# Expert routing and the merging of expert matrices moved into the cross-attention stage of a decoder layer

## What was changed

`route_and_merge` is gone. In its place:

- The low-rank products for W1 and W3 (sixteen, `low_rank`) run on TensorE at the start of cross-attention and ScalarE copies them into the matrices' place. The matrices are loaded in sixteen pieces of 512 KB, and VectorE adds one piece twice per chunk (`merge`).
- VectorE chooses the experts of chunk n - 2 during chunk n, TensorE ranks its rows, and VectorE computes each row's place in a buffer `sorted` that has a fixed region for each expert and choice. GpSimd scatters the rows there, each with its token number in a 257th column.
- Behind the last chunk VectorE makes small tables (`tabulate`) of which rows of `sorted` belong to each tile. W2 is loaded, and its low-rank products are added, in part by TensorE through a multiplication with the identity (`low_rank2`).
- To make room, the matrices and the working tiles of cross-attention share memory. `x1m`, `xT`, `qT` and `x2` have one buffer and not two, and `pT` holds three groups of heads and not four.
- The experts gather from `sorted` by `row_of`, four tiles ahead and not two, and VectorE makes each tile's `place_of` column from the gathered token numbers.

```diff
@@ cross_block and what it calls @@
+def low_pairs():
+
+    return [(w, k, q, i) for w in range(2) for k in range(KT) for q in range(2) for i in range(2)]
+def w2_pairs():
+
+    return [(q, i, m) for q in range(2) for i in range(2) for m in range(2)]
+W2_BANK = (0, 1, 1, 1, 1, 1, 1, 0)
+W2_ADDED = (0, 6, 7)
+def choose(nc, step, ro, c):
+    t = slice(c * TT, (c + 1) * TT)
+    logits, hot, before = ro["logits"][:, t, :], ro["hot"], ro["before"]
+    equal, key, rest, best = ro["equal"], ro["key"], ro["rest"], ro["best"]
+    values = logits
+    for n in range(2):
+        top = ro["top"][:, n, t]
+        step(nc.vector.tensor_reduce(top, values, AXX, ALU.max))
+        step(nc.vector.tensor_tensor(equal[:, :, :], values, top.unsqueeze(2).to_broadcast([P, TT, E_]), ALU.is_equal))
+        step(nc.vector.scalar_tensor_tensor(out=key[:, :, :], in0=equal[:, :, :], scalar=1.0 / 16,
+                                            in1=ro["order"][:, :].unsqueeze(1).to_broadcast([P, TT, E_]),
+                                            op0=ALU.add, op1=ALU.mult))
+        step(nc.vector.tensor_reduce(best[:, :], key[:, :, :], AXX, ALU.max))
+        step(nc.vector.tensor_tensor(equal[:, :, :], key[:, :, :], best[:, :].unsqueeze(2).to_broadcast([P, TT, E_]),
+                                     ALU.is_equal))
+        step(nc.vector.tensor_copy(hot[:, t, n, :], equal[:, :, :]))
+        if n == 0:
+            step(nc.vector.scalar_tensor_tensor(out=rest[:, :, :], in0=equal[:, :, :], scalar=-3e38, in1=logits,
+                                                op0=ALU.mult, op1=ALU.add))
+            values = rest[:, :, :]
+    for tile in range(c * TT, (c + 1) * TT):
+        last = nc.vector.tensor_tensor(before[:, tile + 1, :], before[:, tile, :],
+                                       hot[:, tile, :, :].rearrange("p n e -> p (n e)"), ALU.add)
+        if tile + 1 < (c + 1) * TT:
+            step(last)
+    return last
+def rank(nc, ro, ps, c):
+    t = slice(c * TT, (c + 1) * TT)
+    nc.tensor.matmul(ps[:, 0:TT * RANKS], ro["tri"][:, :], ro["hot"][:, t, :, :].rearrange("p t n e -> p (t n e)"),
+                     start=True, stop=False)
+    return nc.tensor.matmul(ps[:, 0:TT * RANKS], ro["ones"][:, :], ro["before"][:, t, :].rearrange("p t m -> p (t m)"),
+                            start=False, stop=True)
+def find_places(nc, release, step, ro, ps, c):
+    t = slice(c * TT, (c + 1) * TT)
+    spread, place = ro["spread"], ro["place"]
+    release(nc.vector.tensor_tensor(spread[:, :, :], ps[:, 0:TT * RANKS].rearrange("p (t m) -> p t m", m=RANKS),
+                                    ro["region"][:, :].unsqueeze(1).to_broadcast([P, TT, RANKS]), ALU.add))
+    step(nc.vector.tensor_tensor(spread[:, :, :], spread[:, :, :], ro["hot"][:, t, :, :].rearrange("p t n e -> p t (n e)"),
+                                 ALU.mult))
+    step(nc.vector.tensor_reduce(place[:, :], spread[:, :, :].rearrange("p t (n e) -> p (t n) e", e=E_), AXX, ALU.add))
+    return nc.vector.tensor_copy(ro["place_u"][:, t, :].rearrange("p t n -> p (t n)"), place[:, :])
+def tabulate(nc, release, step, ro, ps, scratch):
+    space = CrossSpace(scratch)
+    passed, part = space.take(P, NT, E_ - 1), space.take(P, NT, E_ - 1)
+    sums = [space.take(P, NT) for _ in range(4)]
+    second, valid = sums[1], sums[2]
+    counts, both, count_i, tiles = ro["counts"], ro["both"], ro["count_i"], ro["tiles"]
+    jumps, gaps, number, dummy = ro["jumps"], ro["gaps"], ro["number"], ro["dummy"]
+    release(nc.vector.tensor_copy(counts[:, :, :].rearrange("p n e -> p (n e)"), ps[:, TT * RANKS:TT * RANKS + RANKS]))
...
+    step(nc.vector.tensor_tensor(passed, ro["slots"][:, :].unsqueeze(2).to_broadcast([P, NT, E_ - 1]),
+                                 ends[:, 0:E_ - 1].unsqueeze(1).to_broadcast([P, NT, E_ - 1]), ALU.is_ge))
+    step(nc.vector.tensor_reduce(sums[0], passed, AXX, ALU.add))
+    step(nc.vector.tensor_copy(ro["tile_expert"][:, :], sums[0][0:1, :]))
+    for n in range(4):
+        step(nc.vector.tensor_tensor(part, passed, gaps[:, n, :].unsqueeze(1).to_broadcast([P, NT, E_ - 1]), ALU.mult))
+        step(nc.vector.tensor_reduce(sums[n], part, AXX, ALU.add))
...
+def scatter_rows(nc, io, ro, x2_all, c, done):
+    for tile in range(c * TT, (c + 1) * TT):
+        for n in range(2):
+            nc.gpsimd.indirect_dma_start(out=io["sorted"],
+                                         out_offset=bass.IndirectOffsetOnAxis(ro["place_u"][:, tile, n:n + 1], 0),
+                                         in_=x2_all[:, tile, 0:ROW].bitcast(I32), in_offset=None).then_inc(done[n], 16)
@@ cross_block, sync @@
+            for n, name in enumerate(("factors1", "factors3")):
+                sp.dma_start(f13[n], io[name].rearrange("q p c -> p q c")).then_inc(f13_loaded, 16)
...
+            load_routing_constants(sp, io, ro, consts_loaded)
+            sp.dma_start(io["sorted"][2 * E_ * T:2 * E_ * T + 2 * P, :], io["dummies"]).then_inc(dummies_stored, 16)
+            load_piece(0)
...
+                if n >= 3:
+                    load_piece(2 * n - 4)
+                load_piece(2 * n - 3)
...
+            for e in range(5):
+                load_bias(e)
+            load_piece(15)
+            sp.wait_ge(l_filled, LOW + PAIRS * NCH)
+            load_bias(5)
+            sp.wait_ge(att_filled, ATT * (NCH - 1) + HG)
+            sp.dma_start(w2[:, 0:6, :, :], io["w2T"][0:6].rearrange("e (k p) c -> p e k c", p=P)).then_inc(w2_loaded, 16)
+            sp.wait_ge(att_filled, ATT * NCH)
+            sp.dma_start(w2[:, 6:E_, :, :], io["w2T"][6:E_].rearrange("e (k p) c -> p e k c", p=P)).then_inc(w2_loaded, 16)
@@ cross_block, tensor @@
+            def low_rank(u):
+                w, k, q, i = low_pairs()[u]
+                if u == 0:
+                    pe.wait_ge(f13_loaded, 32)
+                if u >= 2:
+                    pe.wait_ge(exp_done, u - 1)
+                for r in range(2):
+                    rows = slice(32 * (2 * i + r), 32 * (2 * i + r) + 32)
+                    last = nc.tensor.matmul(ps_l[u % 2][:, r, :], f13[w][rows, q, k * P:(k + 1) * P], f13[w][rows, q, D:3 * D],
+                                            start=True, stop=True)
+                last.then_inc(l_filled, 1)
+            def low_rank2(u):
+                q, i, m = w2_pairs()[u]
+                into = ps_l[W2_BANK[u]]
+                if u == 0:
+                    pe.wait_ge(f2_loaded, 16)
+                    pe.wait_ge(exp_done, LOW + PAIRS * NCH)
+                elif u == 7:
+                    pe.wait_ge(w2_added, 1)
+                elif u >= 2:
+                    pe.wait_ge(w2_copied, u - 1)
+                alone = u in W2_ADDED
+                if not alone:
+                    pe.wait_ge(w2_loaded, 32)
+                    for r in range(2):
+                        nc.tensor.matmul(into[:, r, :], ident[:, :],
+                                         w2[:, 4 * q + 2 * i + r, 2 * m:2 * m + 2, :].rearrange("p m c -> p (m c)"),
+                                         start=True, stop=False)
+                for mm in range(2):
+                    for r in range(2):
+                        rows = slice(32 * (2 * i + r), 32 * (2 * i + r) + 32)
+                        a = (2 * m + mm) * P
+                        last = nc.tensor.matmul(into[:, r, mm * D:(mm + 1) * D], f2[rows, q, a:a + P], f2[rows, q, 2 * D:3 * D],
+                                                start=alone, stop=alone or mm == 1)
+                last.then_inc(w2_filled, 1)
...
             project(0, 0)
             project(0, 1)
+            for u in range(10):
+                low_rank(u)
             turn_x1(0)
+            low_rank(10)
+            low_rank(11)
             queries(0)
+            for u in range(12, LOW):
+                low_rank(u)
             for n in range(NCH):
...
+            low_rank2(0)
             turn_x2(NCH - 1)
+            ranks(NCH - 2)
             gate(NCH - 1)
+            low_rank2(1)
+            ranks(NCH - 1)
+            for u in range(2, 8):
+                low_rank2(u)
             pe.wait_ge(verdict, 1)
@@ cross_block, scalar @@
                 act.wait_ge(l_filled, use + 1)
+                if group >= GROUPS:
+                    freed = group - GROUPS
+                    act.wait_ge(att_filled, ATT * (freed // HG) + OH + freed % HG + 1)
+                first = HPG * (group % GROUPS) + head % HPG
+                nc.scalar.activation(pT[:, first:first + 3:2, :], ps_l[use % 2][:NK, :, :], ACT.Exp,
+                                     bias=neg_shift[:NK, 0:1], scale=HD ** -0.5).then_inc(exp_done, 1)
+            def copy_low(u):
+                w, k, q, i = low_pairs()[u]
+                act.wait_ge(l_filled, u + 1)
+                nc.scalar.activation(w13[w][:, 4 * q + 2 * i:4 * q + 2 * i + 2, k, :], ps_l[u % 2][:, :, :], ACT.Copy
+                                     ).then_inc(exp_done, 1)
@@ cross_block, vector @@
```

(113 more changed lines are left out.)

599 lines of the change are left out of this document (286 added, 313 removed).

## The computation

```
x = layernorm(x + self_attention(x))         # 4 x 1024 tokens, D = 256, 16 heads, bias by distance
x = layernorm(x + cross_attention(x, ctx))   # 77 context rows, masked
x = layernorm(x + moe(x))

def moe(x):                                  # E = 8 experts, K = 2, HID = 512, R = 16
    scores = softmax(x @ Wg.T)
    weights, indices = top_k(scores, 2);  weights /= weights.sum(-1)
    h1 = x @ (W1 + B1 @ A1).T + b1           # per expert; low-rank terms merged into W by the kernel
    h3 = x @ (W3 + B3 @ A3).T + b3
    y  = (silu(h1) * h3) @ (W2 + B2 @ A2).T + b2
    return sum of the two chosen y, by their weights
```

## Where the time went without the edit

| stretch, us | what runs | PE | DVE | ACT | POOL | granted clock | GB/s |
|---|---|---|---|---|---|---|---|
| 780 to 800 | cross-attention | 19.80 | 11.10 | 12.65 | 5.49 | 0.99 | 74 |
| 820 to 840 | cross-attention | 19.80 | 8.15 | 10.52 | 8.60 | 0.91 | 0 |
| 880 to 890 | last chunk's norm and gates | 5.77 | 3.54 | 1.19 | 1.21 | 0.50 | 0 |
| 890 to 900 | between stages | 0.17 | 0.31 | 1.28 | 3.98 | 0.50 | 25 |
| 910 to 920 | routing | 0.00 | 9.17 | 0.00 | 0.58 | 0.50 | 329 |
| 930 to 940 | one-hot rounds | 9.39 | 5.32 | 0.00 | 3.24 | 0.50 | 377 |
| 960 to 970 | merging | 10.00 | 7.98 | 0.00 | 0.00 | 1.00 | 19 |
| 1400 to 1420 | experts | 18.34 | 7.45 | 5.04 | 3.89 | 1.00 | 25 |

### One profiled run, no edit

One profiled execution on the slowest core, in us unless ns is written; L12 is line 12 of the kernel. 1 busy time (PEld: TensorE's weight loads), 2 busy tenths in 40 slices (PEclk: granted clock), 3 DMA queues, 4 the chain that ended last, 5 costly groups with the idle time before them and its releaser, 6 DMA issues. The chain is left out here.

```text
span 1475.2 us, 19316 instructions
## 1 busy us (share of the span) xinstructions
PE 1354.6 (92%) x6462; PEld 621.9 (42%) x6462; DVE 856.6 (58%) x1244; ACT 811.4 (55%) x991; POOL 662.8 (45%) x461
## 2 busy tenths in 40 slices
PE   8987999999999999976999972998999999999966
PEld 3533222222222222213555541854666666666645
DVE  3534788888888888862454544582344343343326
ACT  4544899999999999972565630002222222222236
POOL 2222677777777777753434311202333333333313
PEclk9998899999999999997999985599999999999988
DMA  6598345574495544423222006902111111111137
GB/s 212 162 351 242 138 81 88 90 229 66 65 243 85 85 75 70 69 69 101 74 66 63 1 0 198 389 27 65 47 45 45 47 46 44 47 48 43 47 124 236
DMA packets 107238, 155.72 MB, mean 106 GB/s; under 512 B 27649, under 2 KB 72102, under 8 KB 106598
## 3 DMA queue, kind: packets, MB, share of 16 engines
q1 hardware_dynamic: 100208, 135.79, 35.1%
q0 software_dynamic: 6816, 18.62, 4.0%
q10 hardware_dynamic: 118, 0.05, 0.0%
HBM read 110.65 MB, written 43.78 MB: 105 GB/s over the span
## 5 line engine op out<-in xcount | busy, mean ns | idle before, releaser
L669 DVE TENSOR_TENSOR sa_probs<-sa_sum,sa_strips 128x1024 f32<-128x1024 f32 x352 | 413.4, 1219 | 74.3 <-PE sa_sum L624 70.2
L711 POOL TENSOR_TENSOR sa_probs<-sa_probs,sa_factors 128x1024 f32<-128x1024 f32 x160 | 381.1, 2382 | 134.5 <-ACT sa_probs L687 134.5
L693 ACT ACTIVATE sa_probs<-sa_probs 128x1024 f32<-128x1024 f32 (+1 forms) x256 | 341.2, 1374 | 0.3 <-DVE sa_probs L669 0.3
L638 PE MATMUL sa_o<-sa_probs,sa_v 128*17 128x512 f32 x2048 | 270.6, 600 | 1.1 <-POOL sa_probs L711 0.6
L1985 PE MATMUL xp_ps_h<-w,arena 128*128 x568 | 257.2, 596 | 1.2 <-ACT arena L2039 1.1
L2039 ACT ACTIVATE arena<-xp_ps_x 128x256 f32<-128x256 f32 x71 | 27.2, 383 | 375.7 <-PE xp_ps_x L1977 375.7
L624 PE MATMUL sa_sum<-sa_q,sa_k 97*128 97x512 bf16 x704 | 199.2, 387 | 6.2 <-PEq L127 4.4
L2078 DVE TENSOR_TENSOR arena<-xp_ps_h,ffn_b 128x1024 f32<-128x1024 f32 x71 | 87.0, 1225 | 195.1 <-PE xp_ps_h L1985 195.1
L687 ACT ACTIVATE sa_probs<-sa_factor 128x1024 f32<-128x1024 f32 x160 | 163.2, 1020 | 29.3 <-PE sa_factor L624 29.3
L624 PEld LDWEIGHTS sa_sum<-sa_q,sa_k 97*128 97x128 bf16 x704 | 48.5, 98 | 251.6 <-DVE sa_probs L669 195.5
L1985 PEld LDWEIGHTS xp_ps_h<-w,arena 128*128 128x128 f32 x568 | 108.3, 191 | 108.5 <-issue 104.9
(11 more groups left out here) (223 smaller groups left out, 1443.5 us busy)
## 6 DMA issues: line engine op xcount, KB each, us to landing
sa_q<-qstack SPq DMA_DIRECT2D x96, 128.0 KB
sa_k<-kstack SPq DMA_DIRECT2D x96, 128.0 KB
sa_strips<-line SPq DMA_DIRECT2D x3, 3840.0 KB, 15.7
oT<-sa_o_out SPq DMA_DIRECT2D x32, 256.0 KB, 2.3
co_y<-y_places SPq DMA_DIRECT2D x16, 512.0 KB, 8.8
kstack<-qp_parts SPq DMA_DIRECT2D x48, 128.0 KB, 3.7
qstack<-qp_parts SPq DMA_DIRECT2D x48, 128.0 KB
sa_factors<-factor_line SPq DMA_DIRECT2D x3, 1920.0 KB, 19.8
```

Source lines behind the costliest of these rows:

```text
L638: last = nc.tensor.matmul(ps_o[n % 2][32 * h:32 * h + VW, :], v[m % 2][:, jt, VW * h:VW * (h + 1)], probs[s % RING][:, h, :], start=(jt == ...
L669: nc.vector.tensor_tensor(probs[s % RING][:, 2 * half:2 * half + 2, :], ps_sum[sums_before(s, half) % 2][:, :, :], strips[hg % 2][:, 2 * h ...
L693: nc.scalar.activation(probs[s % RING][:, 0:heads, :], probs[s % RING][:, 0:heads, :], ACT.Exp, scale=0.25).then_inc(exp_done, 1)
L711: nc.gpsimd.tensor_tensor(probs[s % RING][:, 2:4, :], probs[s % RING][:, 2:4, :], factors[hg % 2][:, :, c1 - CH:c1][:, :, ::-1], ALU.mult) ...
```

## A guess before measuring

The prediction put the 111 us gap before the first expert tile on the path, with the experts behind it bound by TensorE. Minus 60 for the gap plus 13 in cross-attention gave minus 47: 1432 us, in 1417 to 1450.

## On the chip

New time over old: 0.9659, so faster.

The changed kernel takes 1426.08 us, the median of four runs (1420.86 to 1436.72), against 1478.26 us for the kernel before (1474.98 to 1479.94). The ratio is 0.9659, with a 95% interval of 0.9594 to 0.9724: 52 us less. The profiled execution took 1421.66 us; the median lies between two runs near 1421 us and two above 1430 us.

What follows compares the result with a forecast made beforehand.

Steps and rivals of the forecast that it cites:

- The cause: Between cross-attention's end and the first expert tile: 111 us without useful TensorE work lie on the path; shortening moves the end equally.
- The length of what stays: Gap before the first expert tile: 40 us on TensorE plus 11 us for block change and first gather, 51 in place of 111.
- TensorE's W2 steps: Behind the last chunk: six steps of about 6 us at the lower clock, a 1.1 us copy each, ending last.
- Minus 60: Gap between cross-attention and the first expert tile: it shrinks from 111 to 51 us, saving 60 us.
- VectorE's chain: Behind the last chunk: one choice 4 us, placing 2, tables 14, three additions of 1.2 us each, near 25 us.
- TensorE's 40 us: Behind the last chunk: six W2 steps at the lower clock with their copies in one bank, near 40 us.
- The start of cross-attention: First part of cross-attention: sixteen low-rank steps, each paced by a copy of 1.1 us, charged at 7 us.
- idle 8.6 us: Start of cross-attention: ten of sixteen low-rank steps fit partly in 8.6 us in which TensorE is idle.
- Seven chunks with choices, additions and scatters: Cross-attention: additions, choices and shared buffers stretch seven chunks by perhaps 0.8 us each, 6 us; most VectorE work hides.
- plus 13: Cross-attention gets longer by 13 us: 7 us at its start and 6 us over seven chunks.

## Looking back

### Why the prediction was right, and which terms were mis-sized

The forecast was 1432 us, in 1417 to 1450, and 1426 us was measured. The cause was right; three terms of the sum were off, and what made the old stage long was only half seen. The steps, one by one:

**The cause.** The prediction said that the stretch between the last gates and the first expert tile lies on the path, that little useful work is in it, and that shortening it moves the end by as much. That held. The main cause of the gain is that this stretch fell from 111.4 us to 38.2 us in the profiled executions; all other stretches together grew by 17.9 us.

**What made that stretch long.** The prediction priced computing: rounds of one-hot matmuls, then merging. It put at nothing the 20 MB of transfers (token rows, three matrices, biases) that ran beside them: the row tables were ready at 953.8 us, W2 had landed at 951.8 and the biases landed at about 959.7. Leaving the one-hot rounds out of the old kernel changed nothing (ratio 1.0008): VectorE then waited 31.5 us for W2, and the little that it gained went into a merging that was 4.5 us longer, in part at half clock. Leaving the merging out as well gave 1446.2 us, and the stage ended with the biases' transfer. Only with the transfers of W1 and W3 gone too did the old kernel reach 1422.3 us, in the region of the changed one. So leaving out the inverse permutation was not worth anything by itself, and the change gains as much as it does because it takes computing and loading out of the stretch together. By the Trainium skill's page "DMA: Bandwidth & Descriptors", section "Specifications", one core gets about 358 GB/s from its memory. The trace doesn't keep to it, and the measured rate decides here: in steps of 5 us from 905 to 950 us the old kernel moved 326 to 398 GB/s, on both sides of the page's figure, and 8 MB less saved 21.8 us, which is 385 GB/s.

**The length of what stays: 51 us said, 38.2 us measured.** The prediction let TensorE's W2 steps end last, at the lower clock, with 6 us a step and 1.1 us for the copy. TensorE did end last. At half clock a step took 6.92 us and the stretch 51.4 us, in a run of the changed kernel without the first low-rank steps. In the profiled execution of the changed kernel the clock rose to full 2.9 us behind the last gates, and a step took 4.17 us. So the mechanism was right and the clock was not. "Minus 60" should have been minus 73 us when the clock returns and minus 60 when it doesn't. The steps were not six full ones, as the prediction had it, but five and two short ones without copy, which comes to nearly the same.

**VectorE's chain, said to be 25 us.** The choice took 3.7 us, the placing 1.0, the tables 13.9 (911.7 to 925.6) and three additions 3.7, together 22.3 us. The sizes were right. The prediction set this chain well below TensorE's 40 us; at full clock the two are closer. With the W2 steps left out VectorE ended 20.9 us behind the last gates, and with them 27.2 us, and the whole stretch fell only from 38.2 to 34.5 us.

**The start of cross-attention: 7 us said, 15.0 us measured.** This term was mis-sized most: its price of the steps was in the right region, and what it left out was the loading. It let ten of sixteen low-rank steps fit partly in an idle 8.6 us. They did: with all sixteen left out the transposes behind the first ten started only 1.8 us earlier. Leaving all sixteen out gave back 9.0 us of the first chunk (62.6 to 53.6 us). That price hangs on the clock as well. In the run without the W2 steps, which kept all sixteen of these, the granted clock of this chunk was 0.91 and not 0.78, and the chunk took 57.3 us, only 3.6 us more than without them. The other 6 us are, as far as the traces show, transfers: 1.5 MB of factors stand ahead of the second chunk's inputs in the queue, so GpSimd's scaling starts 3.4 us later, and an addition waits 5.4 us for its 512 KB, of which I estimate that 2.2 us count. No run moved these transfers, so this last part is argued from one trace.

**Seven chunks with choices, additions and scatters: 6 us said, 1.3 us measured.** VectorE's busy time there rose from 81.5 to 123.0 us and GpSimd's from 57.9 to 110.8 us, and the seven chunks took 166.7 us for 165.4. But the clock was 0.94 after and 0.92 before. At an equal clock of 0.91 the chunks took 169.8 us in the changed kernel without the first low-rank steps, and 165.9 us in the old kernel without the rounds. So at an equal clock the price is nearer 4 us, by this one pair. From one execution to the next the seven chunks move by as much: in four profiled executions with the old chunks they took 165.4 to 168.9 us at a clock of 0.92 to 0.89, and in four with the new chunks 163.4 to 169.8 us at 0.96 to 0.91. VectorE's and GpSimd's idle time did hide most of the work.

**The sum.** Minus 60 plus 13 was said. Minus 73.2, plus 17.4 in cross-attention, minus 1.0 ahead of it and plus 1.5 behind the first expert tile were measured. The saving and the cost were both put too small and made up for each other in part, so that the forecast lies so near the median is partly luck. The median of 1426 us is itself the middle between runs of 1421 and 1430 us.

### What to carry to other kernels

When a stage computes and loads side by side, leave the computing out of it before pricing a change: here 34 us of dependent work were worth nothing by themselves, as the loading beside them ended as late. Engines that are half idle in a long stage bound by TensorE are a good place for both, and what costs most is the start: 15.0 of the 17.4 us that cross-attention grew by lie in its first chunk, where the added work and its loads stand ahead of the chunk's own. Where TensorE works in short bursts behind a lull, price the stretch at both clocks.

### What the runs showed of the hardware that I had not expected

The changed kernel's four runs spread over 15.9 us, four of the old one over 5.0 us and thirteen of it, on another occasion, over 10.6 us. With their mean granted clocks the four runs of the changed kernel are 1420.86 us (0.956), 1421.66 (0.956), 1430.49 (0.950) and 1436.72 (0.945). The same program behind the last gates took 38.2 us at a granted clock of 0.77 and 51.4 us at 0.50, a difference of 13.2 us. The program ahead of it was the same. In the first execution TensorE had worked without a pause from 902.6 us when the clock rose at 909; in the second it worked without one from 899.4 to 908.8 us, and the clock stayed at half to the end of the steps. The kernel of the second execution, the changed one without the sixteen first steps, ran six times, four times in 1412.8 to 1418.3 us and twice in 1432.1 and 1432.3 us; the execution of 51.4 us is one of these two, and 13.2 us less would put it at 1418.9. That the changed kernel's runs of 1430 and 1437 us lost their time in this stretch is inferred, as neither was profiled; the first chunk, 57.3 or 62.6 us by its clock, can have a part in it. Four idle matmuls put ahead of the last norm's transposes left the clock at half when the W2 steps began, as it was without them, and the four runs took 1417.4 to 1424.6 us, too few to say that they help. The Trainium skill's page "TensorE: Matmul & The Clock Gate", section "What's actually happening", says that the gate's check is free-running and not tied to the kernel, so that the point at which the clock rises varies from run to run. These two executions agree with that in kind; here it decided over 13.2 us.
